# DLRM tower: units 1 and 2 transposed and stored at an earlier place, z2 fold at group 6, the last MLP split over two banks

## The edit

- Unit 1 is transposed inside `layer0(0)`, behind its first group, and ScalarE copies and stores it ahead of `layer0_done(0)`.
- Unit 2 is transposed ahead of the first group of layer 2 of unit 0 (before: the sixth), and ScalarE copies and stores it ahead of `layer0_done(1)`. GpSimd issues unit 2's last eight gathers in one go, with `sum_z(0, 0)` behind them and behind `far_products(1)`.
- `fold_z2` of a finished block is at group 6 of layer 1 instead of group 4.
- The last block: `fold_z01` stands ahead of the last group of layer 2, the z01 half of h1 ahead of `fold_last_z2`; h1's four chunks lie two to a bank and are taken out in two halves; h2's two chunks are in two banks, one taken out by ScalarE and the other by VectorE; the `keep_busy` counts around it go from 4 and 3 to 2 and 1. VectorE's last two sums swap places.

```diff
...
-        def h1_ps(i):
-
-            return x2_ps[:, 0:TILE] if i == NB - 1 else aux[:, 0:TILE]
+        def h1_ps(i, c):
+
+            at = TILE * (c // 2) + P * (c % 2) if i == NB - 1 else P * c
+            return (x2_ps if i == NB - 1 else aux)[:, at:at + P]
+
+        def h2_ps(i, n):
+
+            at = 0 if i == NB - 1 and n == 1 else TILE + P * n
+            return aux[:, at:at + P]
...
             for p in range(NU):
-                before, after = {0: ((2, 2, 2, 2), 4), 1: ((4, 8, 0, 0), 4)}.get(p, ((3, 3, 3, 3), 4))
+                before, after = {0: ((8, 0, 0, 0), 4), 1: ((4, 8, 0, 0), 4)}.get(p, ((3, 3, 3, 3), 4))
                 if p >= SMALL:
                     pool.wait_ge(ring_ready, layer1_turn(p, 0) + 1)
-                if p == 0:
-                    sum_z(0, 0)
                 gather(before[0])
...
                     far_products(1)
+                    sum_z(0, 0)
                 layer2(p)
...
                     act.wait_ge(h2_mm, i)
-                nc.scalar.activation(h1[:], h1_ps(i).rearrange("p (c n) -> p c n", n=P), ACT.Relu).then_inc(h1_ready, 1)
+                nc.scalar.activation(h1[:], aux[:, 0:TILE].rearrange("p (c n) -> p c n", n=P), ACT.Relu).then_inc(h1_ready, 1)
+
+            def finish_last_h1():
+                for half in range(2):
+                    act.wait_ge(h1_mm, NB + half)
+                    if half == 0:
+                        act.wait_ge(h2_mm, NB - 1)
+                    nc.scalar.activation(h1[:, 2 * half:2 * half + 2, :],
+                                         x2_ps[:, TILE * half:TILE * half + 2 * P].rearrange("p (c n) -> p c n", n=P),
+                                         ACT.Relu).then_inc(h1_ready, 1)
...
                     act.wait_ge(y_mm, i)
-                for c in range(C2):
-                    last = nc.scalar.activation(h2[:, c, :], aux[:, TILE + P * c:TILE + P * c + P], ACT.Relu,
-                                                bias=bt2_sb[:, c:c + 1])
+                for c in range(1 if i == NB - 1 else C2):
+                    last = nc.scalar.activation(h2[:, c, :], h2_ps(i, c), ACT.Relu, bias=bt2_sb[:, c:c + 1])
                 last.then_inc(h2_ready, 1)
...
             copy_rep(0)
+            copy_x0(1)
             layer0_done(0)
-            copy_x0(1)
             act.wait_ge(mlp_in, 8 * 16)
...
                 layer1_done(p)
+                if p == 0:
+                    copy_x0(2)
                 if p + 1 < NU:
                     layer0_done(p + 1)
-                if p + 2 < NU:
+                if p and p + 2 < NU:
                     copy_x0(p + 2)
...
                     finish_y(i - 1)
+                if p == NU - 1:
+                    copy_z01(NB - 1)
                 layer2_done(p)
-            copy_z01(NB - 1)
             copy_z2(NB - 1)
-            finish_h1(NB - 1)
+            finish_last_h1()
             finish_h2(NB - 1)
...
                 dve.wait_ge(acc_read, unit(p, l) + 1)
+                if l == 1:
+                    dve.wait_ge(x2_sb_ready, p + 1)
                 nc.vector.tensor_tensor(r[:, 0:4 * s], r[:, 0:4 * s], r[:, 4 * s:8 * s], ALU.add).then_inc(z_last, 1)
...
                 layer2(p)
-            sum_z(NU - 2, 2, 0)
-            sum_z(NU - 1, 1, 1)
+            sum_z(NU - 1, 1, 0)
+            sum_z(NU - 2, 2, 1)
+            dve.wait_ge(h2_mm, NB)
+            nc.vector.tensor_scalar(h2[:, 1, :], h2_ps(NB - 1, 1), bt2_sb[:, 1:2], 0.0, ALU.add, ALU.max).then_inc(h2_last, 1)
...
                     done.then_inc(ring_used, 1)
+                    if p == 0 and n == 0:
+                        transpose_x0(1)
                 if p == 0:
...
                 for c in range(C1):
-                    nc.tensor.matmul(h1_ps(i)[:, P * c:P * c + P], wt1_sb[:, 0, P * c:P * c + P], mlp_in_01[:],
-                                     start=(c == 0), stop=False, skip_group_check=True)
+                    nc.tensor.matmul(h1_ps(i, c), wt1_sb[:, 0, P * c:P * c + P], mlp_in_01[:],
+                                     start=(c == 0 or i == NB - 1 and c == 2), stop=False, skip_group_check=True)
...
                 for c in range(C1):
-                    last = nc.tensor.matmul(h1_ps(i)[:, P * c:P * c + P], wt1_sb[0:rows, 1, P * c:P * c + P],
+                    last = nc.tensor.matmul(h1_ps(i, c), wt1_sb[0:rows, 1, P * c:P * c + P],
                                             mlp_in_2d[0:rows, i, :], start=False, stop=True, skip_group_check=True)
+                    if i == NB - 1 and c == 1:
+                        last.then_inc(h1_mm, 1)
                 last.then_inc(h1_mm, 1)
...
                 for c in range(C1):
+                    if i == NB - 1 and c == 2:
+                        pe.wait_ge(h1_ready, NB + 1)
                     for n in range(C2):
-                        last = nc.tensor.matmul(aux[:, TILE + P * n:TILE + P * n + P], wt2_sb[:, c, P * n:P * n + P],
-                                                h1[:, c, :], start=(c == 0 and n == 0), stop=(c == C1 - 1),
+                        last = nc.tensor.matmul(h2_ps(i, n), wt2_sb[:, c, P * n:P * n + P],
+                                                h1[:, c, :], start=(c == 0 and (n == 0 or i == NB - 1)), stop=(c == C1 - 1),
                                                 skip_group_check=True)
...
                 for c in range(C2):
+                    if i == NB - 1 and c == 1:
+                        pe.wait_ge(h2_last, 1)
                     last = nc.tensor.matmul(y_ps, wt3_sb[:, c:c + 1], h2[:, c, :], start=(c == 0), stop=(c == C2 - 1))
...
             layer0(0)
-            transpose_x0(1)
             pe.wait_ge(w1_in, 16)
...
                         fold_z01(i - 1)
-                    if q == 0 and i and g == 4:
+                    if q == 0 and i and g == 6:
                         fold_z2(i - 1)
...
                 for n in range(DEFERRED if p == NU - 2 else NG):
-                    if p + 2 < NU and n == {0: 5, 1: 4}.get(p, 1):
+                    if p + 2 < NU and n == {0: 0, 1: 4}.get(p, 1):
                         transpose_x0(p + 2)
...
                         mlp_y(i - 1)
+                    if p == NU - 1 and n == NG - 1:
+                        fold_z01(NB - 1)
                     layer2_group(p, n)
-            fold_z01(NB - 1)
-            keep_busy(4, bank(NU - 1, 1))
-            fold_last_z2()
             pe.wait_ge(mlp_in_ready, 2 * NB - 1)
             mlp_h1_01(NB - 1)
+            fold_last_z2()
+            keep_busy(2, bank(NU - 1, 1))
             pe.wait_ge(mlp_in_ready, 2 * NB)
             mlp_h1_2d(NB - 1)
-            keep_busy(3, bank(NU - 1, 1))
+            keep_busy(1, bank(NU - 1, 1))
             mlp_h2(NB - 1)
```

More of the change, by code:

```diff
@@ L166, in build @@
         h2_ready = sem("h2_ready")
+        h2_last = sem("h2_last")
         y_mm = sem("y_mm")
```

## The program it belongs to

```python
e = jnp.stack([tbl_0[ids[:, 0]], ..., tbl_31[ids[:, 31]]], axis=1)      # (512, 32, 16)
xk, outs = e, []
for W in (W0, W1, W2):                                                  # 64 maps each
    xk = jax.nn.relu(jnp.einsum('bmd,bhd,mhk->bkd', e, xk, W))
    outs.append(jnp.sum(xk, axis=2))
h = jnp.concatenate([jnp.concatenate(outs, axis=1), dense_ctx], axis=1) # (512, 208)
h = jnp.maximum(h @ W_top1 + b_top1, 0.0)                               # 512 wide
h = jnp.maximum(h @ W_top2 + b_top2, 0.0)                               # 256 wide
y = h @ W_top3                                                          # (512, 1)
```

## Where the time went without the edit

| | |
|---|---|
| time, median of 3 runs | 341.12 us (339.85 to 341.16) |
| profiled execution: its time, its span | 339.62 us, 337.8 us |
| TensorE busy | 303.2 us, 90% |
| VectorE busy | 291.1 us, 86% |
| GpSimd busy | 233.9 us, 69% |
| ScalarE busy | 93.6 us, 28% |
| chain that ended last | TensorE 42%, GpSimd 23%, issue 11%, VectorE 11%, DMA 10% |

### Its profile

How to read it: one execution, slowest core, us unless ns; L and a number is a source line. 1 busy time by engine, 2 the same in 40 slices (tenths; PEclk the granted TensorE clock), 3 DMA queues, 4 the chain that set the end, 5 groups by cost and what they waited for, 6 DMA issues and landing times.

```text
span 337.8 us, 4489 instructions
## 1 busy us (share of the span) xinstructions
PE 303.2 (90%) x1766; PEld 142.0 (42%) x1766; DVE 291.1 (86%) x169; ACT 93.6 (28%) x183; POOL 233.9 (69%) x246
## 2 busy tenths in 40 slices
PE   0296799499899989999999999999999999999996
PEld 0183466154223335443334356433343465433246
DVE  2017799599999999999999999999999999996950
ACT  1001241430155013702180117220730236006102
POOL 4777787787758887797789776978794207900940
PEclk9999879989999999999999999999999999999999
DMA  6569667987995995179907992779459913200000
GB/s 216 148 190 379 212 245 237 394 350 256 349 408 163 419 405 199 53 263 402 386 12 274 368 404 69 256 278 408 173 185 420 416 76 126 124 0 2 0 0 2
DMA packets 23791, 78.27 MB, mean 232 GB/s; under 512 B 11509, under 2 KB 16121, under 8 KB 18522
## 3 DMA queue, kind: packets, MB, share of 16 engines
q1 hardware_dynamic: 12466, 75.35, 57.7%
q10 hardware_dynamic: 7208, 1.58, 2.3%
q0 software_dynamic: 4096, 1.06, 2.3%
HBM read 76.40 MB, written 1.57 MB: 231 GB/s over the span
## 4 chain that ended last, share of the span: by engine, by line
PE 42%; POOL 23%; issue 11%; DVE 11%; DMA 10%; ACT 2%; SPq 1%; ACTq 0%; DVEq 0%; POOLq 0%
PE acc L695 31%; POOL gath L359 20%; DMA gath<-table,rows_sb 5%; DVE ring L620 4%; DVE x0sh_own L636 3%; PE x_ps L695 3%; DMA x0far<-x_scratch 3%; DVE x0sh_shared L636 3%; PE aux L817 2%; POOL relu_z L368 2%; DMA x_scratch<-x_t 2%; ACT x_ps L435 1%; PE aux L716 1%; DVE x0sh_shared L631 1%; POOL x0sh_own L392 1%
## 5 line engine op out<-in xcount | busy, mean ns | idle before, releaser
L695 PE MATMUL acc<-ring,w_sb 128*64 128x512 f32 (+1 forms) x720 | 150.1, 564 | 12.4 <-DVE ring L607 9.2
L359 POOL DMA_INDIRECT gath<-table,rows_sb x128 | 121.8, 951 | 39.4 <-issue 33.0
L620 DVE TENSOR_TENSOR ring<-x0sh_own,x_ps 128x2048 f32<-128x2048 f32 (+1 forms) x54 | 106.6, 2044 | 0.0
L392 POOL TENSOR_TENSOR x0sh_own<-x0sh_own,x_sb 128x1024 f32<-128x1024 f32 (+1 forms) x34 | 75.5, 2255 | 35.1 <-ACT x_sb L435 35.1
L695 PEld LDWEIGHTS acc<-ring,w_sb 128*64 128x64 f32 x720 | 60.4, 142 | 93.7 <-issue 61.9
L695 PE MATMUL acc<-x0sh_own,w_sb 128*64 128x512 f32 (+1 forms) x384 | 75.8, 542 | 0.3 <-DVE x0sh_own L636 0.3
L636 DVE TENSOR_TENSOR x0sh_own<-x0sh_own,x_ps 128x2048 f32<-128x2048 f32 (+1 forms) x36 | 68.1, 1955 | 0.0
L435 ACT ACTIVATE x_ps<-acc 64x512 f32<-64x512 f32 (+1 forms) x70 | 36.9, 527 | 79.8 <-PE acc L695 61.8
L607 DVE TENSOR_TENSOR ring<-x0sh_own,aux 128x2048 f32<-128x2048 f32 (+1 forms) x18 | 36.3, 2046 | 23.6 <-DMA x0sh_own<-x_scratch 18.3
L695 PEld LDWEIGHTS acc<-x0sh_own,w_sb 128*64 128x64 f32 x384 | 27.1, 137 | 41.9 <-issue 34.2
L620 DVE TENSOR_TENSOR ring<-x0sh_shared,x_ps 128x2048 f32<-128x2048 f32 (+1 forms) x18 | 36.0, 2044 | 0.0
(11 more groups left out here) (53 smaller groups left out, 125.2 us busy)
## 6 DMA issues: line engine op xcount, KB each, us to landing
x0sh_own<-x_scratch SPq DMA_DIRECT2D x14, 2048.0 KB, 16.0
x0sh_own<-x_scratch SPq DMA_DIRECT2D x18, 1024.0 KB, 7.3
x0sh_shared<-x_scratch SPq DMA_DIRECT2D x7, 2048.0 KB, 7.8
x0rep<-x_scratch SPq DMA_DIRECT2D x7, 512.0 KB, 3.7
gath<-table,rows_sb POOLq DMA_INDIRECT x128
x0sh_own<-x_scratch SPq DMA_DIRECT2D x4, 512.0 KB, 5.2
x0sh_shared<-x_scratch SPq DMA_DIRECT2D x2, 1024.0 KB, 8.8
w_sb<-w SPq DMA_DIRECT2D x2, 512.0 KB, 5.8
```

The lines of the kernel that those rows point to most:

```text
L359: pool.indirect_dma_start(out=gath[p % 2][:, D * jj:D * jj + D], out_offset=None, in_=table, in_offset=bass.IndirectOffsetOnAxis(ap=rows_s ...
L392: nc.gpsimd.tensor_tensor(chunk, chunk, x2_sb[:, 0:width(p)], ALU.mult).then_inc(p2_pool, 1)
L620: nc.vector.tensor_tensor(by_tile(ring_slot(p, turn), p), by_tile(x0_chunks(p, GC * g, GC), p), over_tiles(x1_ps, p, GC), ALU.mult).then_i ...
L695: last = nc.tensor.matmul(to[64 * t:64 * t + 64, 0:n], w, prod[:, n * t:n * t + n], start=start, stop=stop)
```

## Timing with the edit

The kernel now needs 1.8% more time.

The changed kernel took 346.13 us (median of 4 runs, 345.65 to 346.65) against 341.14 us for the kernel before (339.85 to 342.38) on the same chip: a ratio of 1.018, 95% interval 1.0147 to 1.0213. It is slower, by 5.0 us between the medians and 6.1 us by the ratio; 339.6 us was forecast, within 337.2 to 341.9. The profiled spans are 344.9 and 337.8 us, 7.1 us apart.

The account below looks back on a forecast made before the run. VectorE hardly idles from about 67 to 309 us, so only its stream's start and the tail move the total. Start 0, z2 fold 0 to 0.5 us, tail 1.5 us less: 341.1 - 1.5 = 339.6 us, range 337.2 to 341.9.

Parts of the forecast that it names:

- the start: When VectorE's stream starts to run without gaps, about 67 us: change put at 0, between -1.5 and +1.5 us.
- the tail: Behind the last layer 2: z01 half of h1 leaves the path, halves of h1 and h2 overlap; 1.5 us less.
- The idle time moves, it isn't saved: Unit 2: VectorE's 3.08 us wait goes, but GpSimd's sum waits about 2.2 us; layer 1 begins at 77.2 us as before.
- VectorE's old wait soaks up unit 1's stall: Layer 0 of unit 0: TensorE's 2.6 us wait for unit 1's gathers is absorbed by VectorE's 2.18 us wait at 41.27 us.
- The z2 fold is worth 0 to 0.5 us: TensorE waits 1.41 us for the fold once, at 125.6 us, while VectorE is busy; gain 0 to 0.5 us.
- The way to slower: GpSimd's 2.2 us delay and TensorE's stall reach unit 3's store and unit 4's transpose: 342.1 us; chance of slower 0.12.

## Afterwards

### Why the prediction was wrong

The forecast was 339.6 us, made of nothing at the start, nothing to half a microsecond of gain from the z2 fold and 1.5 us of gain in the tail. The time was 346.13 us. Main cause: the two stores moved ahead on ScalarE held up GpSimd, and with it sixteen gathers of unit 3 and the far products of unit 2, which began 4.62 us late (75.53 us instead of 70.91); behind them VectorE ran 3.72 us late by layer 1 of unit 3 (0.80 us of that from its first product on). The larger share is unit 2's, whose copy and store now stand ahead of taking out layer 0 of unit 1, which a small sum on GpSimd waits for. The kernel before with that part alone took 1.31%, 4.5 us, more; with nothing else changed but the sum moved behind four of the gathers it took 0.15% more, no measurable difference.

| part, alone on the kernel before | ratio | VectorE begins layer 1 of unit 3, us |
|---|---|---|
| none (the kernel before) | 1 | 112.42 |
| unit 2's transpose, copy and store sooner | 1.0131 | 116.87 |
| the same, GpSimd's sum behind four gathers | 1.0015 | 112.30 |
| unit 1's transpose, copy and store sooner | 1.0076 | 113.44 |
| z2 fold at group 6 | 1.0064 | 111.64 |
| last block's MLP | 0.9930 | 112.18 |
| all of the change | 1.0180 | 116.14 |

Where VectorE begins is read from one profiled run each, and its first product alone differed by up to 1.1 us between them (24.26 to 25.38 us); the ratios are the measure. The four parts add up to 1.31 + 0.76 + 0.64 - 0.70 = 2.0%, the whole measured 1.8% (1.47 to 2.13). The parts' intervals are wide, though (1.31% is 0.41 to 2.21, 0.76% is 0.31 to 1.21), so that unit 2's part is the largest rests on few runs, and the waits share their path: in the changed kernel GpSimd waited 1.52 us at that sum, 1.72 us for ScalarE, which unit 1's stall had made late, and 1.58 us for unit 1's far load.

- **"The idle time moves, it isn't saved": the step that was mis-sized.** The start was put at 0, between -1.5 and +1.5 us. The chain was forecast as it came out: ScalarE takes out layer 0 of unit 1 later, GpSimd's sum waits, the far products of unit 2 come late, TensorE can't end layer 0, VectorE waits ahead of layer 1 of unit 2. GpSimd's delay was put at 2.2 us, just what the path had to spare: before, ScalarE had the result out at 74.98 us and VectorE took it up at 77.19. The delay was 4.62 us, and the lower clock added 0.90 us, so that VectorE began layer 1 of unit 2 3.28 us late. Several things were missing. The last of unit 2's gathers was issued at 42.54 us and its transpose came at 48.73 us, not at 47, with ScalarE, which works in order, waiting for it. And unit 2's own loads, forecast 3 us sooner, were issued 0.7 us sooner (54.60 us instead of 55.33), since they also wait for layer 2 of unit 0 to free their buffers. GpSimd had the two other waits as well. The one gain, VectorE's wait of 3.08 us ahead of layer 0 of unit 2 that goes, came out as forecast partly by luck: the layer began 0.94 us sooner, and for the other 2.14 us VectorE was late itself. On top came the clock: behind 6.59 us of idle time TensorE's granted clock was 0.65 from 76 to 82 us, and the sixteen far matmuls took 1.97 us instead of 1.07. By the Trainium skill, "PSUM — Partial Sum Buffer", section "Engine vs sequencer instructions", the queues of ScalarE, VectorE and GpSimd are strict first-in first-out; the trace agrees: with unit 2's part alone, gathers that did not need the sum stood behind it while it waited 4.71 us.
- **VectorE's old wait soaks up unit 1's stall: wrong.** The forecast was that TensorE's wait of 2.6 us for unit 1's gathers, in the middle of layer 0 of unit 0, would vanish in a wait of 2.18 us that VectorE had later. The stall was sized right (2.49 us, and 2.27 us with this part alone), and VectorE did lose its wait of 2.18 us. But ScalarE was late too, and GpSimd's layer 2 of unit 0 waited for its second copy of x2, 1.72 us, and 1.37 us with this part alone. The sixteen far matmuls behind the stall also took 1.07 us instead of 0.63. With unit 1's transpose, copy and store alone moved the kernel took 0.76%, 2.6 us, more.
- **The z2 fold is worth 0 to 0.5 us: the wrong sign.** Moving the fold from group 4 to group 6 was priced by TensorE's wait of 1.41 us alone. Who comes behind it was not followed: ScalarE copies z2 out and then x0rep into the same PSUM tile, and VectorE's layer 0 of the next unit reads that. At group 4 the x0rep copy began at 126.36 us and VectorE wanted it at 130.00; at group 6 VectorE waits 3.01, 1.43 and 1.43 us. Alone the move cost 0.64%, 2.2 us, less than its 6.56 us of waits there, as it takes smaller waits for x2 away. Those were 1.14 us in the kernel before's trace, but 2.86 to 3.56 us in the five other kernels traced with the fold at group 4, so an estimate of what the fold cost in the changed kernel is 2.3 to 3.0 us of its 5.87.
- **The tail: right.** 1.5 us was forecast, from the z01 half of h1 leaving the path and the halves of h1 and h2 that overlap; the traces show 1.34 us, and with the last block's MLP changed alone the kernel took 0.70% less (0.37 to 1.03%). The halves of h1 are worth 0.18 us of it (h2's matmuls start 0.47 us behind the eviction's start instead of 0.65) and those of h2 0.29 us (2.48 us from its first matmul to y's instead of 2.77), against 0.2 and 0.3 us forecast.
- **The way to slower** (GpSimd's delay and TensorE's stall reaching unit 3's store and the transpose of unit 4) had the right origin, but it was priced at 342.1 us with a chance of 0.12, and the delay reached VectorE before that, at layer 1 of unit 2. Unit 4's transpose did come 5.8 us later, at 110.22 us instead of 104.42, with 2.67 us of idle time before it. Not all of that is the change's: with the last block's MLP changed alone, whose start is that of the kernel before, it came at 106.41 us with 2.82 us of idle time.

What stays open: the sum was not moved behind gathers in the changed kernel itself, so how much of its 6.1 us that would take back is not measured. Of the lower clock only the 0.90 us in the far matmuls is placed on the path; no run held the clock up through the idle stretch.

### What to carry to other kernels

When work is moved ahead on an in-order engine, list what stood there before and who waits for it on other engines, and follow each of those to the next buffer they share: here a store moved by a few microseconds held up a small sum, and that sum held up sixteen gathers that did not need it. Put independent issues ahead of anything that may wait. A consumer moved later must be checked against every later user of its tile, not only against the wait it had; and a transpose that is already ended by its data's arrival gains nothing from a place further ahead.

### What the runs showed of the hardware

Gathers took longer to land beside other transfers, though no run varied that alone. In the kernel before, unit 0's last gather was issued at 12.68 us, ahead of all shifted loads, and its transpose began at 15.09 us, 2.4 us later; with shifted loads under way unit 1's last was issued at 22.69 us and the transpose began at 29.38 us, and unit 3's at 69.96 and 76.69 us, 6.7 us later in both. The DMA engines moved 54 GB/s from 12 to 15 us, and 344 and 328 GB/s from 23 to 29 and from 70 to 76 us.

One idle stretch of TensorE cost twice in the changed kernel: 6.59 us of waiting for the far products, and then, at a granted clock of 0.65 from 76 to 82 us instead of 1.00, the same sixteen matmuls of 256 columns in 3.09 us instead of 1.93.
